# Whole context chunks in two buffers of their own, and another order of loads on the queue of a decoder layer

**Trace summary.** The page is one execution under the profiler, slowest core; times in us unless marked ns, Lnnn a source line. Parts: engine busy times, 40 slices in busy tenths (PEclk is TensorE's granted clock), DMA queues, the critical chain, the costliest instruction groups (busy, mean ns, idle before and its releaser), DMA issues. The chain is left out here.

```text
span 2943.4 us, 60490 instructions
## 1 busy us (share of the span) xinstructions
PE 2715.1 (92%) x20528; PEld 2506.9 (85%) x20528; DVE 2083.0 (71%) x4144; ACT 1953.6 (66%) x4164; POOL 1652.4 (56%) x1674
## 2 busy tenths in 40 slices
PE   6698999999789999999988999999988899999997
PEld 4488989899659999999866999999976799999995
DVE  2268777878556878787844787878774487878785
ACT  3367676767556767676744776777765576767774
POOL 2349898866414656565721565656561265656563
PEclk8799999999899999999999999999999999999998
DMA  4436565622311212121241121212142121212111
GB/s 151 144 108 229 170 219 172 214 89 94 135 54 44 87 58 87 58 91 54 75 155 53 44 94 51 94 51 94 51 162 58 51 71 66 80 66 80 66 44 65
DMA packets 96911, 281.69 MB, mean 96 GB/s; under 512 B 9824, under 2 KB 18144, under 8 KB 93536
## 3 DMA queue, kind: packets, MB, share of 16 engines
q1 hardware_dynamic: 96608, 277.83, 27.7%
HBM read 233.75 MB, written 44.04 MB: 94 GB/s over the span
## 5 line engine op out<-in xcount | busy, mean ns | idle before, releaser
L550 POOL TENSOR_TENSOR kept_s<-kept_s,mrow 128x512 f32<-128x512 f32 (+1 forms) x896 | 1066.3, 1221 | 578.7 <-ACT mrow L784 578.7
L1111 DVE TENSOR_TENSOR pl<-sp,ph 128x512 fp32r<-128x512 f32 (+1 forms) x896 | 576.9, 644 | 63.6 <-ACT sp L799 62.4
L794 ACT ACTIVATE ph<-kept_s 128x512 fp32r<-128x512 f32 (+1 forms) x896 | 534.1, 596 | 43.6 <-POOL kept_s L550 39.7
L799 ACT ACTIVATE sp<-kept_s 128x512 f32<-128x512 f32 (+1 forms) x896 | 506.2, 565 | 5.4 <-DVE sua L1119 5.4
L1185 PE MATMUL dn<-ph,vh 128*128 128x256 f32 (+1 forms) x1664 | 490.1, 295 | 2.2 <-DVE pl L1111 1.3
L1185 PE MATMUL dn<-ph,vl 128*128 128x256 f32 (+1 forms) x1664 | 472.5, 284 | 0.0
L1185 PE MATMUL dn<-pl,vh 128*128 128x256 f32 (+1 forms) x1664 | 471.5, 283 | 0.0
L1119 DVE TENSOR_TENSOR sua<-sp,sua 128x512 f32<-128x512 f32 (+1 forms) x640 | 400.1, 625 | 0.0
L776 ACT ACTIVATE kept_s<-bank 128x512 f32<-128x512 f32 x384 | 228.6, 595 | 225.3 <-PE bank L1185 223.6
L776 ACT ACTIVATE kept_s<-sp 128x512 f32<-128x512 f32 x384 | 228.7, 595 | 184.6 <-PE sp L1185 180.7
L1185 PEld LDWEIGHTS dn<-ph,vh 128*128 128x128 f32 (+1 forms) x1664 | 317.7, 191 | 10.3 <-DVE pl L1111 3.2
(11 more groups left out here) (160 smaller groups left out, 6858.2 us busy)
## 6 DMA issues: line engine op xcount, KB each, us to landing
wqx<-wq SPq DMA_DIRECT2D x128, 512.0 KB, 3.4
wox<-wo SPq DMA_DIRECT2D x64, 1024.0 KB, 4.9
wk<-wk SPq DMA_DIRECT2D x32, 512.0 KB, 3.3
wvx<-wv SPq DMA_DIRECT2D x16, 1024.0 KB, 6.6
raw<-in_ctx_t SPq DMA_DIRECT2D x48, 200.0 KB, 2.5
wqk<-in_ws SPq DMA_DIRECT2D x16, 513.0 KB, 4.5
raw<-in_wq_in SPq DMA_DIRECT2D x32, 256.0 KB, 3.9
wq<-hib SPq DMA_DIRECT2D x32, 256.0 KB, 2.0
```

Source lines behind the costliest of these rows:

```text
L550: nc.gpsimd.tensor_tensor(kept_s[:, n % 2, i:z, :], kept_s[:, n % 2, i:z, :], mrow[:, n % 2, :].unsqueeze(1).broadcast_to([P, z - i, S]), ...
L794: nc.scalar.activation(ph[:, k % PH, 0:cols], src, ACT.Exp, scale=XSCALE).then_inc(ph_ok, 1)
L799: nc.scalar.activation(pbank[k % 2][:, 0:cols], src, ACT.Exp, scale=XSCALE).then_inc(pr_ok, 1)
L1111: nc.vector.tensor_tensor(pl[:, k % PH, 0:cols], src, ph[:, k % PH, 0:cols], ALU.subtract).then_inc(pl_ok, 1)
```

**Starting point.**

| what | value |
|---|---|
| median of 3 runs | 2941.45 us (2939.88 to 2943.82) |
| the profiled execution | 2945.16 us |
| its span in the trace | 2943.4 us |
| TensorE busy | 2715.1 us, 92% |
| VectorE busy | 2083.0 us, 71% |
| ScalarE busy | 1953.6 us, 66% |
| GpSimd busy | 1652.4 us, 56% |
| context loads `raw<-in_ctx_t` of 200.0 KB | 48, 2.5 us each from issue to landing |
| projection weights `wqk<-in_ws` of 513.0 KB | 16, 4.5 us each |

**Task.**

```python
x = layernorm(x + self_attn(x))       # x [4,256,512]; rope on Q and K, causal mask
q = x @ Wq + bq                       # 32 heads of 128
k, v = split(ctx @ Wkv + bkv)         # ctx [4,1601,512]; 8 key/value heads
x = layernorm(x + (softmax(q k.T / sqrt(128)) v) @ Wo + bo)
x = layernorm(x + x @ base_W.T + sum_top2(gate_e * 2 * (x @ A_e.T) @ B_e.T))
```

**Modification.** The context is loaded as four whole chunks per group, each 128 x 1601, into two buffers `craw` that nothing else of this stage uses; the ring `raw` is left to the weights. The queue's order is new: the next module's projection weights are issued ahead of the pieces and splits of the current one. At the start of groups 1 to 3 the weights of module 1 and the second context chunk go ahead of the experts' weights, the output projection and the `wo` pair, which used to be issued before the self-attention stage began. `load_context(b + 1, 0)` is issued at the end of the cross-attention of group `b`.

```diff
-SA_RAW = ["c", "w", "c", "w", "c", "w", "c"]
-SA_W = SA_RAW.count("w")
+SA_W = 3
+CTX_SLOTS = 2
...
+            craw = sb("craw", [P, CTX_SLOTS, LK], stack=st)
...
-        raw_free, split_hi = sem("raw_free"), sem("split_hi")
+        raw_free, split_hi, ctx_ok = sem("raw_free"), sem("split_hi"), sem("ctx_ok")
+        ctx_ld = [sem(f"ctx_ld{n}") for n in range(CTX_SLOTS)]
...
+            def expert_weights():
+
+                sp.dma_start(wgat[:, :, :], wga).then_inc(f_ld, 16)
+                sp.dma_start(wbt[:, :, :], wb).then_inc(f_ld, 16)
+                sp.dma_start(wlbt[:, :, :], wlb).then_inc(f_ld, 16)
...
-            def load_raw(r, src, width):
-
-                if r >= 2:
-                    sp.wait_ge(raw_free, r - 1)
-                sp.dma_start(raw[:, r % 2, 0:width], src).then_inc(raw_ld[r % 2], 16)
-
-            def load_context(b, m, k, r):
-
-                a, z = CTX_PIECES[k]
-                load_raw(r, ctx_t[b, m, :, a:z], z - a)
+            def load_context(b, m):
+
+                q = b * NM + m
+                if q >= CTX_SLOTS:
+                    sp.wait_ge(ctx_ok, (q - CTX_SLOTS + 1) * len(CTX_PIECES))
+                sp.dma_start(craw[:, q % CTX_SLOTS, :], ctx_t[b, m, :, 0:LK]).then_inc(ctx_ld[q % CTX_SLOTS], 16)
...
-                load_raw(raw_of_weight(k), src[i, :, c * 512:(c + 1) * 512], 512)
+                if k >= 2:
+                    sp.wait_ge(raw_free, k - 1)
+                sp.dma_start(raw[:, k % 2, :], src[i, :, c * 512:(c + 1) * 512]).then_inc(raw_ld[k % 2], 16)
...
+            def split_one(k):
+
+                load_weight(k + 1)
+                store_weight(k)
+
+            def next_qk(b, m):
+
+                t = b * NM + m
+                sp.wait_ge(s_qk, at(t, 2, 2))
+                sp.wait_ge(s_qkb, at(t, 2, 2))
+                sp.dma_start(wqk[:, :], ws[m + 1, :, 0:W_QK]).then_inc(wqk_ld, 16)
+
+            def next_v(b, m):
+
+                t = b * NM + m
+                sp.wait_ge(s_vp, at(t, 1, 1))
+                sp.dma_start(wv[:, :], ws[m + 1, :, W_QK:W_QK + D]).then_inc(wv_ld, 16)
...
             sp.dma_start(xt[:, :, :], x_t[0]).then_inc(xt_ld, 16)
             first_weights()
-            sp.dma_start(wos[:, :, :], wso).then_inc(wo1_ld, 16)
-            sp.dma_start(xres[:, :, :], x[0]).then_inc(x_ld, 16)
+            load_context(0, 0)
+            load_weight(0)
             for b in range(nb):
+                next_qk(b, 0)
+                next_v(b, 0)
+                load_context(b, 1)
+                if b:
+                    expert_weights()
+                sp.dma_start(wos[:, :, :], wso).then_inc(wo1_ld, 16)
+                if b == 0:
+                    sp.dma_start(xres[:, :, :], x[0]).then_inc(x_ld, 16)
+                else:
+                    sp.wait_ge(job, b * NJ)
+                    load_o(b * NHB // 2)
                 for m in range(NM):
-                    t = b * NM + m
-                    if m + 1 < NM:
-                        sp.wait_ge(s_qk, at(t, 2, 2))
-                        sp.wait_ge(s_qkb, at(t, 2, 2))
-                        sp.dma_start(wqk[:, :], ws[m + 1, :, 0:W_QK]).then_inc(wqk_ld, 16)
-                        sp.wait_ge(s_vp, at(t, 1, 1))
-                        sp.dma_start(wv[:, :], ws[m + 1, :, W_QK:W_QK + D]).then_inc(wv_ld, 16)
-                    for k in range(len(CTX_PIECES)):
-                        load_context(b, m, k, raw_at(b, m, 2 * k if b == 0 else k))
-                        if b == 0:
-                            if k:
-                                store_weight(m * SA_W + k - 1)
-                            if k < SA_W:
-                                load_weight(m * SA_W + k)
+                    if m + 2 < NM:
+                        next_qk(b, m + 1)
+                    if b == 0:
+                        split_one(m * SA_W)
+                        split_one(m * SA_W + 1)
+                    if m + 2 < NM:
+                        next_v(b, m + 1)
+                    if b == 0:
+                        split_one(m * SA_W + 2)
+                    if m + 2 < NM:
+                        load_context(b, m + 2)
...
-                        if k == NM * SA_W:
-                            load_weight(k)
...
                     sp.wait_ge(sc_mm, (b + 1) * NHB * NSL)
                     sp.dma_start(xt[:, :, :], x_t[b + 1]).then_inc(xt_ld, 16)
                     first_weights()
+                    sp.wait_ge(rd_mm, (b + 1) * NHB)
+                    load_context(b + 1, 0)
                 sp.wait_ge(pv_mm, (b + 1) * NHB * NSL)
-                sp.dma_start(wgat[:, :, :], wga).then_inc(f_ld, 16)
-                sp.dma_start(wbt[:, :, :], wb).then_inc(f_ld, 16)
-                sp.dma_start(wlbt[:, :, :], wlb).then_inc(f_ld, 16)
-                if b + 1 < nb:
-                    sp.dma_start(wos[:, :, :], wso).then_inc(wo1_ld, 16)
-                sp.wait_ge(job, (b + 1) * NJ)
-                load_o((b + 1) * NHB // 2)
+                if b + 1 == nb:
+                    expert_weights()
...
+            def ctx_low_part(b, m, k):
 
                 a, z = CTX_PIECES[k]
                 pool.wait_ge(split_hi, b * CTX_N + m * len(CTX_PIECES) + k + 1)
-                nc.gpsimd.tensor_tensor(ctxl[:, m, a:z], raw[:, r % 2, 0:z - a], ctxh[:, m, a:z],
-                                        ALU.subtract).then_inc(raw_free, 1)
+                nc.gpsimd.tensor_tensor(ctxl[:, m, a:z], craw[:, (b * NM + m) % CTX_SLOTS, a:z], ctxh[:, m, a:z],
+                                        ALU.subtract).then_inc(ctx_ok, 1)
...
-                r = raw_of_weight(k)
-                pool.wait_ge(raw_ld[r % 2], 16 * (r // 2 + 1))
+                pool.wait_ge(raw_ld[k % 2], 16 * (k // 2 + 1))
                 if k:
                     pool.wait_ge(w_st, 32 * k)
-                nc.gpsimd.tensor_copy(hib[:, :], raw[:, r % 2, :]).then_inc(w_hi, 1)
+                nc.gpsimd.tensor_copy(hib[:, :], raw[:, k % 2, :]).then_inc(w_hi, 1)
                 pool.wait_ge(w_hi, k + 1)
-                nc.gpsimd.tensor_tensor(lob[:, :], raw[:, r % 2, :], hib[:, :], ALU.subtract).then_inc(raw_free, 1)
+                nc.gpsimd.tensor_tensor(lob[:, :], raw[:, k % 2, :], hib[:, :], ALU.subtract).then_inc(raw_free, 1)
...
-                    r = raw_at(b, mc, 2 * k if b == 0 else k)
+                    q = b * NM + mc
                     a, z = CTX_PIECES[k]
-                    act.wait_ge(raw_ld[r % 2], 16 * (r // 2 + 1))
-                    high_part(ctxh[:, mc, a:z], raw[:, r % 2, 0:z - a])
+                    act.wait_ge(ctx_ld[q % CTX_SLOTS], 16 * (q // CTX_SLOTS + 1))
+                    high_part(ctxh[:, mc, a:z], craw[:, q % CTX_SLOTS, a:z])
...
-                pe.wait_ge(raw_free, raw_at(b, NM - 1, 3 if b else len(SA_RAW) - 1) + 1)
+                pe.wait_ge(ctx_ok, (b + 1) * CTX_N)
```

More of the change, by code:

```diff
@@ L150 @@
 W_AT = {w: i for i, w in enumerate(W_PIECES)}
-SA_RAW = ["c", "w", "c", "w", "c", "w", "c"]
-SA_W = SA_RAW.count("w")
+SA_W = 3
+CTX_SLOTS = 2
 HEAD_W = 3
-def raw_at(b, m, i):
-    if b == 0:
[L159 to L167, removed]
 NQ = 2 * NM
@@ L384, in store_weight @@
                 sp.dma_start(dst[i, :, 0, cols], hib[:, :].bitcast(F32)).then_inc(w_st, 16)
-                sp.wait_ge(raw_free, raw_of_weight(k) + 1)
+                sp.wait_ge(raw_free, k + 1)
                 sp.dma_start(dst[i, :, 1, cols], lob[:, :].bitcast(F32)).then_inc(w_st, 16)
+            def split_one(k):
[10 more added lines that the diff above has]
+                sp.dma_start(wv[:, :], ws[m + 1, :, W_QK:W_QK + D]).then_inc(wv_ld, 16)
             def kept(b, *piece):
@@ L420, in _ @@
             first_weights()
-            sp.dma_start(wos[:, :, :], wso).then_inc(wo1_ld, 16)
-            sp.dma_start(xres[:, :, :], x[0]).then_inc(x_ld, 16)
+            load_context(0, 0)
+            load_weight(0)
             for b in range(nb):
-                for m in range(NM):
-                    t = b * NM + m
-                    if m + 1 < NM:
-                        sp.wait_ge(s_qk, at(t, 2, 2))
-                        sp.wait_ge(s_qkb, at(t, 2, 2))
-                        sp.dma_start(wqk[:, :], ws[m + 1, :, 0:W_QK]).then_inc(wqk_ld, 16)
-                        sp.wait_ge(s_vp, at(t, 1, 1))
-                        sp.dma_start(wv[:, :], ws[m + 1, :, W_QK:W_QK + D]).then_inc(wv_ld, 16)
-                    for k in range(len(CTX_PIECES)):
-                        load_context(b, m, k, raw_at(b, m, 2 * k if b == 0 else k))
-                        if b == 0:
-                            if k:
-                                store_weight(m * SA_W + k - 1)
-                            if k < SA_W:
-                                load_weight(m * SA_W + k)
+                next_qk(b, 0)
[9 more added lines that the diff above has]
+                    load_o(b * NHB // 2)
+                for m in range(NM):
+                    if m + 2 < NM:
[9 more added lines that the diff above has]
```

(16 more changed lines are left out.)

**Estimate beforehand.** The prediction took TensorE, busy 92% of the span, to bound the kernel. 17 us from the first self-attention stage and 13.5 from the later three made 30.5: 2941.45 - 30.5 = 2911 us, range 2899 to 2926.

**Outcome.** Run time went down by 1.6%.

The changed kernel takes 2895.76 us (median of 4 runs, 2888.7 to 2898.24) against 2940.66 us beside it: a ratio of 0.9841, with an interval of 0.9822 to 0.9861. The profiled execution spans 2896.4 us, 47.0 less than before. Each engine has the same number of instructions as before and nearly the same busy time, over a shorter span.

What follows compares the result with a forecast made beforehand.

Steps and rivals of the forecast that it cites:

- 17 us for the first stage: First self-attention stage: total gain forecast, from 10.6 us for the two `wqk` waits and 6.5 us for context waits.
- Both `wqk` waits of the first stage end: First self-attention stage: TensorE's waits of 7.23 and 7.06 us end, as the weights are issued before the blocking pieces.
- Behind each of them stands a wait of 4.6 us for ScalarE's copy `pt`: First stage, behind the `wqk` waits: next step starts at 49.7 instead of 55.1 us; 5.3 us gained each, 10.6 in all.
- ScalarE's waits for context count in three quads, 6.5 us: First stage, ahead of the exponentials: context waits of about 3 us end, on the path in three quads; 6.5 us gained.
- The clock in the first stage: First self-attention stage: the prediction named no clock term and counted only ended waits there.
- The later three stages give 4.5 us each, 13.5 us: Second to fourth self-attention stages: weights ahead of the experts' megabytes shorten `wqk` waits and matmuls; 4.5 us each, 13.5 in all.
- The strongest way to a slower kernel, late expert weights: Three stages: experts' and output weights land after first use, about 10 us each; first stage gains half; kernel 2962 us.

**Why the forecast had the direction and missed the size.**

The main cause of the 45 us is the first self-attention stage, which fell from 124.64 to 83.56 us. In it two kinds of wait stood side by side, both behind the one in-order queue. The queue could not issue the next projection weights `wqk` (TensorE waited 14.3 us for them). And it could not issue the next context piece until a buffer of the shared ring was free (the queue stood there 68.6 us, ScalarE waited 25.6 us for pieces, and TensorE 24.6 us for ScalarE's copy `pt`). The buffer is freed by GpSimd, but GpSimd was busy only 40.3 us and waited 86.5 us for ScalarE's high parts, which come at fixed places of ScalarE's own program. So the chain was a loop through all of them: queue, GpSimd, ScalarE, TensorE, and back to the queue.

Either part alone keeps TensorE from gaining much. Early projection weights with the old ring cut the stage by 7.0 us: their waits ended, and those for `pt` grew from 24.6 to 30.6 us. Own buffers with the old order cut it by 13.5 us (16.8 in a second kernel, which had the old start of the later groups too): ScalarE's waits for context nearly ended, and those of TensorE for `wqk` grew from 14.3 to 20.3 (18.3) us; of the 13.5 us only 5.1 are less idle time, and 8.4 are less busy time at a higher granted clock (0.83 for 0.77). Both together cut it by 41.1. In time, the own buffers with the first stage's old order and the new start of the later groups gave a ratio of 0.9928 (0.9901 to 0.9955), the early projection weights alone 0.9986 (0.9969 to 1.0002), and the whole change 0.9841 (0.9822 to 0.9861).

The forecast had 17 us for the first stage, where 41.1 were measured. Three of its steps there share the miss of 24 us: 6 in the projection waits, 9 in the context waits, and the remaining 9, which fit the clock. Point by point:

- *Both `wqk` waits of the first stage end.* Right: 14.3 us before, none after.
- *Behind each of them stands a wait of 4.6 us for ScalarE's copy `pt`, so that each gives only 5.3 us, 10.6 in all.* This step failed. The figure was read at a place without a projection (4.52 us there) and taken for ScalarE's own pace. It was the ring's doing: ScalarE had waited 3.17 us for a context piece just before. After the change the waits of 4.52 and 4.78 us are 1.30 and 1.90 us, and the steps behind the two projections do not wait for `pt` at all. From the moment TensorE went idle to its next step behind the projection it took 9.95 and 9.78 us before, and the same work takes 1.46 us each after: 16.8 us for the two. With the ring kept the reading holds: in the kernel with early projection weights and the old ring that step started at 50.01 us, where 49.7 was forecast.
- *ScalarE's waits for context count in three quads, 6.5 us.* Too small. They occurred in all eight quads, 25.6 us in total. In five of them TensorE then waited 3.5 to 4.8 us for `pt`; two more stood in the shadow of the `wqk` waits, and the last cost TensorE nothing. The three quads that were counted gave 9.3 us, the two that were not 6.1: TensorE's waits for `pt` fell from 24.6 to 9.2 us.
- *The clock in the first stage.* It was given no term there. The granted clock rose from 0.77 to 0.92, and the same 652 instructions of TensorE were busy 71.65 us instead of 83.96: 12.3 us, almost a third of the stage's gain. Some 3 of these belong to the projections of the second point.
- *The later three stages give 4.5 us each, 13.5 us.* Mis-sized: they gave 3.9, 2.0 and -0.2 us, and even that is not clear of noise. One stage's wait, 4.63 us, was carried over to all three; the other two were 2.52 and 2.65 us, and in another kernel with the same code in these groups all three were 2.5 to 2.6. Also 1.5 us of wait for ScalarE's `vx` stays in each, not 0.75. With the experts' weights back in front the waits were 5.7 to 6.1 us and the kernel took 2903.31 us, 7.6 us more than the changed kernel, with overlapping intervals.
- *The strongest way to a slower kernel, late expert weights.* It did not happen: no wait of TensorE for `wgat`, `wbt` or `wos` appears in the later stages.

That the range was missed by only 3 us owes something to luck: the later stages, counted 8 us too high, made up for a third of what the first was counted too low.

The sum of what the trace shows is 41.1 + 3.9 + 2.0 - 0.2 = 46.8 us, against 47.0 between the two spans. That whole chunks move in larger transfers is no part of it: with four transfers per chunk the kernel took 2896.34 us.

On the clock the trace's rows are plain: six projection matmuls took 2.93 us behind a wait of 7.23 us and 1.51 us without it, and twelve took 5.49 us behind 4.63 us, 2.83 without. Over the first six the granted clock was 0.50, and 1.00 over the same six after the change (52.37 to 55.09 us and 39.38 to 40.84 us of the two timelines): these are its levels of 1.2 and 2.4 GHz. The Trainium skill, TensorE: Matmul & The Clock Gate, section "HAM oscillation — how this bites in real kernels", describes waits for a DMA that let the array fall back to the lower clock time and again; this trace agrees, with 0.77 granted in the stage before and 0.92 after.

On the transfers the Trainium skill, Perfetto Trace Analysis, section "DMA Optimizations", says that small transfers cost more each, and also that splitting them may let some start sooner. Here rows of 1600 bytes in place of 6404 moved the time by 0.6 us between medians, within both intervals, so neither effect shows.

What stays open: the parts of the first stage's order were not undone one by one. With own buffers and that order undone the stage took 27.5 us longer. By that trace 20.3 us are the two waits for `wqk`, and at most some 4 us come from the context chunk that was no longer issued a module ahead; what it brings to load each weight piece one ahead is not shown by itself. Nor was the clock's part changed by itself; its 12.3 us are read from the traces.

**What to carry to other kernels.**

When one in-order queue serves several consumers, read a wait that seems to be an engine's own pace once more: ask what that engine, and then the queue, was waiting for in the same stretch, since a wait behind a wait may have the same cause and end with it. Follow the chain until it ends or closes: the engine that a queue waits for may itself be idle, as GpSimd was here, waiting for the engines that the queue should feed. Two waits behind one blocking queue hide each other, so each part tried alone looks small (here 7 and 13.5 us of stage) while both are worth 41. And where TensorE's gaps close, count the matmuls' own time at the higher clock too.

**What the runs showed of the hardware.**

Kernels with the same order of work in a stage ran it at different granted clocks. The first stage of the changed kernel had 0.92 and 71.65 us of busy TensorE; with the experts' weights put back in front in the later groups, and with four transfers per chunk, it had 0.96 and 68.66 or 68.28 us. The waits for `pt` were 9.2 us in all three, so these 3 us were no wait but busy time at another clock. Waits can differ too: two kernels with the same first stage (own buffers, old order) took 107.86 and 111.11 us, with 18.3 and 20.3 us of waits for `wqk`. So a difference of 3 us between two stages, each taken from one trace, says nothing by itself; the waits tell what kind it is.
